# One load phase, transposed rows on chip, maxima in pairs, two banks for exponents: attention with experts on one core

## The chip, the cores and the metric

The kernel runs on 1 core of one Trainium2 chip. The metric is device time in microseconds (us); of several runs the median counts. Engines are called PE (TensorE), DVE (VectorE), ACT (ScalarE), POOL (GpSimd) and SP (SyncE, which only issues transfers here).

## What is computed

Rows `x` of 16 batches, 512 positions, 128 features. Each is normalised; attention with 16 heads of 8 and a layer of 16 experts both read the normalised rows; both results are added to `x`.

```python
xn = _layernorm(x, axis=-1)
x = x + _L0_attn_ref(xn, Wqkv, bqkv, Wout, bout) + _L0_ffn_ref(xn, router_w1, router_w2, w1, w2, w3)

# attention
q, k = apply_rope(q, k)
scores = jnp.einsum('bhqd,bhkd->bhqk', q, k) / math.sqrt(Hd)
probs = jax.nn.softmax(scores, axis=-1)
out = jnp.einsum('bhqk,bhkd->bhqd', probs, v)
...
# experts: each takes 32 positions of each batch
router_logits = jax.nn.silu(hidden_states @ router_w1) @ router_w2
expert_probs = jax.nn.softmax(router_logits.transpose(0, 2, 1), axis=-1)
expert_weights, token_indices = jax.lax.top_k(expert_probs, cap)
expert_inputs = jax.vmap(lambda h, i: h[i])(hidden_states, token_indices)
gate = jax.nn.silu(jnp.einsum('becd,edf->becf', expert_inputs, w1))
value = jnp.einsum('becd,edf->becf', expert_inputs, w2)
expert_out = jnp.einsum('becf,efd->becd', gate * value, w3)
weighted = expert_out * expert_weights[..., None]
```

## The kernel before

A loop of steps from -12 to 255 sets the order on all engines; each engine has its own copy of it and they meet at semaphores. Sixteen steps make a batch. In step s and for j = 0 to 3, PE computes

- one score tile of 128x512 for the maxima (`score_for_max`, L537) of twelve steps later (LEAD = 12). DVE reduces it to the maximum of each query (`maximum`, L870). Tiles rotate over the PSUM banks SM.
- from step 0 on, one score tile for the exponents (`score_for_exp`, L554), transposed, with two extra rows that subtract the maxima. ACT takes the exponent (L782) into `probsT`. Tiles rotate over the banks ST.

The two kinds of tiles use opposite halves of PE's rows (the scores are bf16 products of parts, 48 rows of a half), so one of each can run side by side. After j = 1 comes `times_v` (L566) of two steps ago: probabilities times values, four heads side by side, into one bank. At the end of a step stands at most one **task**, whose place is in the table `TASKS`; all tasks share one bank, `misc`, which is free again when `misc_free` counts up. Tasks are: `q`, `k`, `v` of a later batch (L513, L518; saved by ACT); `c`, the transposition of a half batch's maxima (L525; high part ACT, low part DVE, then SP moves them into `q_stack`); `o`, the output projection (L574; copied by ACT); `l`, router logits; `route`; and per expert `xe` (transposes gathered rows, copied by ACT), two `gate` (L631; tanh on ACT L767, then a product on DVE L936), two `value` (L631; a product on DVE L940) and two `y` (L637; half a bank copied by ACT L772). ACT handles the task of step s-1 in step s between exponent 0 and exponent 1; DVE handles it right behind the first maximum of the step. Every fourth step ACT also copies a finished group from times_v's bank to `oT` (L738).

Ahead of and during the steps below 0 each batch's rows are loaded (`load_x`), measured on DVE (`statistics`, L822), finished on POOL (`spread`), normalised (`layer_norm`, on ACT L696), turned on PE (`turn_row`, L476), copied (`save_xT`, L680) and run through the router's first product (`hidden_row` L488, `router_tanh` L686, `hidden` L814). `xn` has four buffers, so row b waits until row b-4 has been stored (`store_xn`). Turned rows of batches 0 to 3 stay in SBUF; the others are stored to DRAM and read back later. For each batch the parts of q and k go through DRAM into `q_stack` and `k_stack` (`store_parts`, `fill_stacks`). The search for the 32 largest per expert runs on DVE in eight pieces (`next_eight`, at the steps of `TOP_AT`); POOL then gathers rows (L1046), and the copy of x into the output (L439), which the experts' sums are added to, must be in place.

## Time and profile before

| | |
|---|---|
| median of 3 runs | 940.12 us (939.26 to 946.44) |
| profiled execution | 943.14 us, its span 941.3 us |
| PE busy | 805.4 us (86%) |
| DVE busy | 747.2 us (79%) |
| ACT busy | 689.6 us (73%) |
| POOL busy | 397.8 us (42%) |
| mean granted clock of PE | 0.94 of full |

Busy shares are over the whole span, in which the steps from 0 on begin at about 116 us. The chain that ended last runs 64% over PE, 13% over DVE, 7% over ACT and 6% over transfers.

### The profile page before, as it was taken

What the parts mean: (1) busy time and instruction counts of PE and PEld (TensorE: products, weight loads), DVE (VectorE), ACT (ScalarE), POOL (GpSimd) and SP (SyncE); (2) the same over time, 40 slices, a digit from 0 to 9 for tenths busy, and PEclk for the clock granted to TensorE, in tenths of its full rate; (3) what the DMA queues carried; (4) which work ended last, traced back from release to release, by engine and by line L of the source; (5) the groups of instructions that cost most, each with busy time, mean ns of one, the idle gap of its engine ahead of it and who ended that gap; (6) DMA issues with size and microseconds to landing.
All of it is one profiled execution on the core that took longest, in us unless ns stands there. A gap on an engine that the chain in (4) does not pass through costs nothing.

```text
span 941.3 us, 14743 instructions
## 1 busy us (share of the span) xinstructions
PE 805.4 (86%) x5034; PEld 234.6 (25%) x5034; DVE 747.2 (79%) x1307; ACT 689.6 (73%) x1365; POOL 397.8 (42%) x389
## 2 busy tenths in 40 slices
PE   4439477879999999999999999999999999999960
PEld 2103111122322222222222232323232222323210
DVE  6448578978988989898988898898988898898400
ACT  2228356667888788878887888878887878888870
POOL 4323000071547372727373644636372738244131
PEclk9559767899999999999999999999999999999995
DMA  6985814145293838374646455645656474632122
GB/s 180 211 179 174 224 40 131 39 122 96 53 184 61 175 61 173 72 157 77 154 81 158 78 139 93 151 68 137 98 136 97 123 129 115 111 55 28 36 32 36
DMA packets 97085, 105.10 MB, mean 112 GB/s; under 512 B 16741, under 2 KB 82790, under 8 KB 93670
## 3 DMA queue, kind: packets, MB, share of 16 engines
q1 hardware_dynamic: 77298, 91.56, 40.7%
q0 software_dynamic: 19712, 12.59, 10.9%
q8 instruction: 40, 0.66, 0.3%
q14 instruction: 35, 0.29, 0.1%
HBM read 56.93 MB, written 50.33 MB: 114 GB/s over the span
## 4 chain that ended last, share of the span: by engine, by line
PE 64%; DVE 13%; ACT 7%; DMA 6%; issue 5%; POOL 2%; SPq 2%; ACTq 0%; POOLq 0%
PE psum L566 21%; PE psum L537 15%; DVE mx L870 8%; PE psum L554 7%; PE psum L631 7%; ACT probsT L782 4%; PE psum L637 4%; PE psum L513 3%; DVE xn L936 2%; PE psum L574 2%; PE psum L518 2%; ACT xn L767 2%; DMA probsT<-in_L_attn_x_dram 1%; DMA xT_dram<-xT_row 1%; DMA stack_dram<-split 1%
## 5 line engine op out<-in xcount | busy, mean ns | idle before, releaser
L870 DVE TENSOR_REDUCE mx<-psum 128x1 f32<-128x512 f32 x1024 | 646.4, 682 | 87.3 <-PE psum L537 85.6
L782 ACT ACTIVATE probsT<-psum 128x512 f32<-128x512 f32 x1024 | 567.3, 600 | 156.1 <-PE psum L554 152.8
L537 PE MATMUL psum<-k_stack,q_stack 48*128 48x512 bf16 x1024 | 328.1, 392 | 45.1 <-DVE mx L870 41.4
L554 PE MATMUL psum<-q_stack,k_stack 50*128 50x512 bf16 x1024 | 323.5, 390 | 7.8 <-DVE rh L814 3.8
L566 PE MATMUL psum<-probsT,v_ones 128*32 128x512 f32 x2048 | 277.8, 614 | 8.7 <-ACT oT L738 7.8
L537 PEld LDWEIGHTS psum<-k_stack,q_stack 48*128 48x128 bf16 x1024 | 68.6, 94 | 403.9 <-DVE mx L870 376.7
L1022 POOL TENSOR_TENSOR full<-raw,consts 128x512 f32<-128x512 f32 x28 | 37.1, 1398 | 186.0 <-ACT raw L666 186.0
L1063 POOL DMA_INDIRECT out_dram<-xt,idx_all x64 | 101.4, 1584 | 19.4 <-issue 14.6
L631 PE MATMUL psum<-xn,w 128*128 128x512 f32 x128 | 72.7, 650 | 3.0 <-DVE xn L936 2.6
L554 PEld LDWEIGHTS psum<-q_stack,k_stack 50*128 50x128 bf16 x1024 | 65.9, 94 | 24.2 <-ACT probsT L782 17.3
L1046 POOL DMA_INDIRECT xg<-xn_rows,idx_all x64 | 62.6, 979 | 20.5 <-issue 18.2
L566 PEld LDWEIGHTS psum<-probsT,v_ones 128*32 128x32 f32 x2048 | 41.7, 108 | 99.1 <-issue 79.1
L1057 POOL TENSOR_TENSOR xt<-xt,w_all 128x512 f32<-128x512 f32 x16 | 16.6, 1035 | 102.8 <-ACT xt L772 99.4
L1076 POOL TENSOR_TENSOR att_sum<-att,bout_bv 128x512 f32<-128x512 f32 x16 | 20.3, 1268 | 85.8 <-ACT att L743 76.1
L1071 POOL TENSOR_TENSOR onorm<-num,rden_all 128x512 f32<-128x512 f32 x16 | 22.1, 1382 | 74.3 <-DMA rden_all<-rden_dram 74.2
L738 ACT COPY oT<-psum 128x512 f32<-128x512 f32 x64 | 38.0, 594 | 1.2 <-PE psum L566 1.2
L637 PE MATMUL psum<-w_sb,xt 128*128 128x128 f32 x256 | 37.1, 288 | 0.0
L881 DVE RECIPROCAL rden<-den 128x64 f32<-128x64 f32 x16 | 8.7, 544 | 35.0 <-DMA den<-o_dram 35.0
L637 PEld LDWEIGHTS psum<-w_sb,xt 128*128 128x128 f32 x256 | 31.0, 191 | 12.6 <-issue 7.9
L936 DVE SCALAR_TENSOR_TENSOR xn<-xn,psum 128x512 f32<-128x512 f32 x32 | 22.0, 688 | 14.6 <-ACT xn L767 14.6
L1029 POOL TENSOR_TENSOR rest<-full,split 128x512 f32<-128x512 f32 x28 | 33.0, 1245 | 0.0
L1035 POOL TENSOR_TENSOR split<-rest,split 128x512 bf16<-128x512 f32 x28 | 32.9, 1238 | 0.0
(101 smaller groups left out, 537.4 us busy)
## 6 DMA issues: line engine op xcount, KB each, us to landing
stack_dram<-split SPq DMA_DIRECT2D x32, 384.0 KB
q_stack<-stack_dram SPq DMA_DIRECT2D x32, 384.0 KB, 6.0
k_stack<-stack_dram SPq DMA_DIRECT2D x32, 384.0 KB, 9.9
stack_dram<-split SPq DMA_DIRECT2D x32, 256.0 KB
o_dram<-oT SPq DMA_DIRECT2D x256, 18.0 KB
xn_rows<-xn SPq DMA_DIRECT2D x16, 256.0 KB, 4.7
stack_dram<-split SPq DMA_DIRECT2D x32, 128.0 KB
out_dram<-in_L_attn_x_dram SPq DMA_DIRECT2D x16, 256.0 KB, 3.1
```

The lines of the kernel that those rows point to most:

```text
L537: nc.tensor.matmul(psum[:, SM[n % 3], :], q_stack[rows, b % SLOTS, a, m * P:(m + 1) * P], k_stack[rows, b % SLOTS, a, :], start=True, stop ...
L554: nc.tensor.matmul(psum[:, ST[m % 3], :], k_stack[rows, b % SLOTS, a, i * P:(i + 1) * P], q_stack[rows, b % SLOTS, a, :], start=True, stop ...
L566: last = nc.tensor.matmul(psum[32 * j:32 * j + 32, PV, :], v_ones[:, b % 2, i, head(g, j)[2], :], probsT[:, 4 * (step % 3) + j, :], start= ...
L631: nc.tensor.matmul(misc, w12[:, b % 2, n, f * P:(f + 1) * P], xe, start=True, stop=True).then_inc(misc_done, 1)
L637: last = nc.tensor.matmul(misc[:, t * P:(t + 1) * P], hT[:, f, t * P:(t + 1) * P], w3_sb[:, b % 2, f, :], start=(f == 0), stop=(f == NF - 1))
L738: nc.scalar.copy(oT[:, g % 2], psum[:, PV, :]).then_inc(oT_made, 1)
L782: nc.scalar.activation(probsT[:, 4 * (step % 3) + j, :], psum[:, ST[m % 3], :], ACT.Exp, scale=SCALE).then_inc(exp_done, 1)
L870: nc.vector.tensor_reduce(mx[:, chunk % 2, at:at + 1], psum[:, SM[n % 3], :], AX_X, ALU.max).then_inc(max_done, 1)
L936: nc.vector.scalar_tensor_tensor(gated, th, 1.0, misc, ALU.add, ALU.mult).then_inc(misc_free, 1)
L1022: op = nc.gpsimd.tensor_tensor(full[:, n], raw[:, n], emb, ALU.mult)
L1046: nc.gpsimd.indirect_dma_start(xg[:, b % 2, t, :], None, xn_rows, bass.IndirectOffsetOnAxis(ap=idx_all[:, b * T + t:b * T + t + 1], axis=0 ...
L1063: nc.gpsimd.indirect_dma_start(out_rows, bass.IndirectOffsetOnAxis(ap=idx_all[:, b * T + t:b * T + t + 1], axis=0), ys[:, t, :], None, com ...
```

## The change

- All sixteen rows of x are loaded ahead of any store. Turned rows of all batches stay in `xT` in SBUF; their way through DRAM is gone. To make room, buffers of late use share memory with early ones (`late`, `xg` in `lg`).
- One DVE instruction reduces two adjacent PSUM banks to two maxima (`maxima`). SM has four banks in place of three, ST two in place of three.
- The first two of eight heads of batch 0 are filled into the stacks apart, ahead of the rest, and PE waits only for them at its first score. Stores of normalised rows come behind both fills. PE turns rows 0 to 5 ahead of the first step.
- `hidden_row` is spread otherwise (two a step in the first four steps); `route` stands at step 16 in place of 21, the experts from 22 in place of 24, the searches two steps earlier. The copy of x to the output is issued in two of every three steps up to 22, and POOL waits for it ahead of the gather, not at step 0.

```diff
 SLOTS = 3
+HEADS_FIRST = 2
 LEAD = 12
...
-FFN_FROM = 24
+ROUTE = 16
+FFN_FROM = 22
...
-    at = {-9: ("q", 2), -8: ("k", 2), -6: ("v", 1)}
-    for g in range(4):
-        at[4 * g - 11] = ("l", g)
+    at = {-10: ("l", 0), -8: ("l", 1), -7: ("q", 2), -6: ("k", 2), -5: ("v", 1), -4: ("l", 2), -3: ("c", 0),
+          0: ("l", 3), ROUTE: ("route", 0)}
...
+def hidden_rows(step):
+
+    at = step + LEAD
+    return (2 * at, 2 * at + 1) if 0 <= at < 4 else (at + 4,) if 4 <= at < 12 else ()
...
-        xT = sb("xT", [P, 4, S])
-        xT_row = sb("xT_row", [P, 2, S])
+        xT = sb("xT", [P, B, S])
...
-        SM, ST, PV, MISC = (0, 1, 2), (3, 4, 5), 6, 7
+        SM, ST, PV, MISC = (1, 0, 3, 2), (4, 5), 6, 7
         misc = psum[:, MISC, :]
-        FIRST_Q, FIRST_K, TURN, HIDDEN, BIAS = (0, 2), (1, 5), (3, 4), (5, 6), 6
+        FIRST_Q, FIRST_K, TURN, HIDDEN, BIAS = (0, 2), (1, 3), 4, (5, 6), 6
...
-            for b in range(4, 8):
+            for b in range(4, B):
...
-                for n, stack in enumerate((q_stack, k_stack)):
-                    for r in range(2):
-                        sp.dma_start(
-                            stack[HALF * r:HALF * r + SCORE_ROWS, slot].rearrange("p a s -> p (a s)"),
-                            stack_dram[b % 2, n].rearrange("c (d r a) s -> r (c d) (a s)", r=2, a=8)[r]
-                        ).then_inc(stacks_in[slot], DMA)
+                for first, end in ((0, HEADS_FIRST), (HEADS_FIRST, 8)) if b == 0 else ((0, 8),):
+                    for n, stack in enumerate((q_stack, k_stack)):
+                        sp.wait_ge(split_out[n], 3 * DMA * (b + 1))
+                        for r in range(2):
+                            sp.dma_start(
+                                stack[HALF * r:HALF * r + SCORE_ROWS, slot, first:end],
+                                stack_dram[b % 2, n].rearrange("c (d r a) s -> r (c d) a s", r=2, a=8)[r][:, first:end]
+                            ).then_inc(stacks_in[slot] if end == 8 else head_in, DMA)
...
-            store_xn(0)
             store_parts(0)
             fill_stacks(0)
-            for b in range(8, 12):
-                load_x(b)
-            store_xn(1)
             store_parts(1)
             fill_stacks(1)
-            for b in range(12, B):
-                load_x(b)
-            store_xn(2)
-            store_xn(3)
+            for b in range(2):
+                store_xn(b)
             set_one_rows()
+            for b in range(2, 6):
+                store_xn(b)
 
             for step in range(-LEAD, LAST):
...
-                if step < 0:
-                    store_xn(step + LEAD + 4)
-                    store_xT(step + LEAD + 4)
-                if step == 3 - LEAD + 4:
+                if -LEAD <= step < 10 - LEAD:
+                    store_xn(step + LEAD + 6)
+                if step == 3:
                     store_parts(2)
+                elif step == 4:
                     fill_stacks(2)
-                if 0 <= step < 16:
-                    sp.dma_start(out_rows[step * S:(step + 1) * S], rows[step * S:(step + 1) * S]).then_inc(out_in, DMA)
+                if 0 <= step < 24 and step % 3 < 2:
+                    piece = rows[(2 * step + 2) // 3 * S:(2 * step + 5) // 3 * S]
+                    sp.dma_start(out_rows[(2 * step + 2) // 3 * S:(2 * step + 5) // 3 * S], piece).then_inc(out_in, DMA)
...
-                after(pe, xT_made, b - 1)
+                after(pe, xT_made, b)
...
+                if n == 0:
+                    pe.wait_ge(head_in, 4 * DMA)
+                if n == (16 if b == 0 else 64 * b):
                     pe.wait_ge(stacks_in[b % SLOTS], 4 * DMA * (b // SLOTS + 1))
-                after(pe, max_done, n - 2)
+                if j % 2 == 0:
+                    after(pe, max_done, n // 2 - 1)
                 rows = slice(HALF * r, HALF * r + SCORE_ROWS)
-                nc.tensor.matmul(psum[:, SM[n % 3], :], q_stack[rows, b % SLOTS, a, m * P:(m + 1) * P],
...
-                after(pe, exp_done, m - 2)
+                after(pe, exp_done, m - 1)
...
-                nc.tensor.matmul(psum[:, ST[m % 3], :], k_stack[rows, b % SLOTS, a, i * P:(i + 1) * P],
+                nc.tensor.matmul(psum[:, ST[m % 2], :], k_stack[rows, b % SLOTS, a, i * P:(i + 1) * P],
...
-            turn_row(2)
-            hidden_row(0)
-            turn_row(3)
-            hidden_row(1)
-            hidden_row(2)
+            for b in range(2, 6):
+                turn_row(b)
...
-                    elif j == 1:
-                        turn_row(step + LEAD + 4)
+                    elif j == 1 and step < 10 - LEAD:
+                        turn_row(step + LEAD + 6)
...
-                if step <= 0:
-                    hidden_row(step + LEAD + 3)
+                for b in hidden_rows(step):
+                    hidden_row(b)
...
-            layer_norm(2)
-            save_xT(2)
-            router_tanh(0)
-            layer_norm(3)
-            save_xT(3)
-            layer_norm(4)
-            router_tanh(1)
+            for b in range(2, 6):
+                layer_norm(b)
+                save_xT(b)
+            layer_norm(6)
...
-                    if j == 1 and step < 0:
-                        save_xT(step + LEAD + 4)
-                        if step < -1:
-                            layer_norm(step + LEAD + 5)
+                    if j == 1 and step < 10 - LEAD:
+                        save_xT(step + LEAD + 6)
+                        if step < 9 - LEAD:
...
-            def maximum(t, j):
+            def maxima(t, j):
                 n = 4 * t + j
-                _, r, a, m, chunk = score_tile(t, j)
+                _, r, a, m, chunk = score_tile(t, j + 1)
                 at = 16 * r + 4 * (a % 4) + m
-                dve.wait_ge(sm_done, n + 1)
-                nc.vector.tensor_reduce(mx[:, chunk % 2, at:at + 1], psum[:, SM[n % 3], :], AX_X, ALU.max
+                first = SM[(n + 1) % 4]
+                dve.wait_ge(sm_done, n + 2)
+                nc.vector.tensor_reduce(mx[:, chunk % 2, at:at + 17:16], psum[:, first:first + 2, :], AX_X, ALU.max
                                         ).then_inc(max_done, 1)
 
...
-            hidden(0)
-            hidden(1)
-            statistics(12, B)
...
-                    if step + LEAD < LAST:
-                        maximum(step + LEAD, j)
+                    if step + LEAD < LAST and j % 2 == 0:
+                        maxima(step + LEAD, j)
...
-                    if j == 2 and step <= 1:
-                        hidden(step + LEAD + 2)
+                    if j == 2:
+                        for b in hidden_rows(step - 1):
+                            hidden(b)
+                    if j == 3 and step < 4 - LEAD:
+                        statistics(step + LEAD + 12, step + LEAD + 13)
...
-                if step == 0:
-                    pool.wait_ge(out_in, DMA * B)
                 if name == "k":
                     split_qk(no)
                 elif name == "route":
+                    pool.wait_ge(out_in, DMA * B)
...
-TOP_AT = ((-3, -1, 1, 3, 5), (7, 9, 11, 13, 15))
+TOP_AT = ((-5, -3, -1, 1, 3), (5, 7, 9, 11, 13))
```

What this does to the order, at three places. First a step with a gate or value task behind it, **on PE**: L537 and L518 are scores for maxima, L554 and L535 scores for exponents, L566 and L547 times_v, L631 and L609 gate or value. Before:

```order
L537 MATMUL psum<-k_stack,q_stack 128x512 [waits max_done]
L554 MATMUL psum<-q_stack,k_stack 128x512 [waits exp_done]
L537 MATMUL psum<-k_stack,q_stack 128x512 [waits max_done]
L554 MATMUL psum<-q_stack,k_stack 128x512 [waits exp_done]
L566 MATMUL psum<-probsT,v_ones 32x512 [waits exp_done]
L566 MATMUL psum<-probsT,v_ones 32x512 x3
```

and changed, with the task ahead of it:

```order
L609 MATMUL psum<-xn,w 128x512 [waits misc_free]
L518 MATMUL psum<-k_stack,q_stack 128x512 [waits max_done]
L535 MATMUL psum<-q_stack,k_stack 128x512 [waits exp_done]
L518 MATMUL psum<-k_stack,q_stack 128x512
L535 MATMUL psum<-q_stack,k_stack 128x512 [waits exp_done]
L547 MATMUL psum<-probsT,v_ones 32x512 [waits oT_made,exp_done]
```

The order is the same; the second score for maxima has no wait of its own now. On **DVE**, around a gate (L936, L910) and a value (L940, L914), before:

```order
L936 SCALAR_TENSOR_TENSOR xn<-xn,psum 128x512 [waits th_made]
L870 TENSOR_REDUCE mx<-psum 128x1 [waits sm_done] x4
L940 SCALAR_TENSOR_TENSOR xt<-psum,xn 128x512 [waits misc_done]
L870 TENSOR_REDUCE mx<-psum 128x1 [waits sm_done] x8
L875 SCALAR_TENSOR_TENSOR cmax<-psum,cmax 32x128 [waits chi_made]
```

and changed:

```order
L910 SCALAR_TENSOR_TENSOR xn<-xn,psum 128x512 [waits th_made]
L844 TENSOR_REDUCE mx<-psum 128x2 [waits sm_done] x2
L914 SCALAR_TENSOR_TENSOR xt<-psum,xn 128x512 [waits misc_done]
L844 TENSOR_REDUCE mx<-psum 128x2 [waits sm_done] x2
L910 SCALAR_TENSOR_TENSOR xn<-xn,psum 128x512 [waits th_made]
```

A product on DVE now stands behind a reduction of two banks in its step, where it stood behind that of one. Second, the start **on SP**, behind the first loads. Before:

```order
L286 DMA probsT<-in_L_attn_x_dram 128x4x128 x4
L292 DMA xn_rows<-xn 128x4x128 [waits xn_made]
L338 DMA stack_dram<-split 128x3x512 [waits split_step]
```

and changed, from the second fill of the stacks on (L345 sets the two extra rows):

```order
L337 DMA q_stack<-stack_dram 48x4096 [waits split_out0]
L337 DMA q_stack<-stack_dram 48x4096
L337 DMA k_stack<-stack_dram 48x4096 [waits split_out1]
L337 DMA k_stack<-stack_dram 48x4096
L289 DMA xn_rows<-xn 128x4x128 [waits xn_made] x2
L345 DMA k_stack<-fill_dram 2x3x4096 x2
L289 DMA xn_rows<-xn 128x4x128 [waits xn_made] x7
```

The first store of normalised rows has moved from ahead of the first parts to behind the second fill. Third, the first gather **on POOL** (`xg` before, `lg` in the changed kernel, whose memory it shares). Before:

```order
L1035 TENSOR_TENSOR split<-rest,split 128x512 [waits split_step] x2
L1046 DMA xg<-xn_rows,idx_all 128x128 [waits xn_out2,xn_out1,xn_out3,xn_out0,misc_free]
L1046 DMA xg<-xn_rows,idx_all 128x128 x7
L1071 TENSOR_TENSOR onorm<-num,rden_all 128x512 [waits rden_in,num_in]
```

and changed:

```order
L1020 DMA lg<-xn_rows,idx_all 128x128 [waits xn_out1,xn_out2,xn_out0,xn_out3,misc_free,out_in]
L1020 DMA lg<-xn_rows,idx_all 128x128 x7
L996 TENSOR_TENSOR full<-raw,consts 128x512 [waits misc_free] x2
L1000 CAST split<-full 128x512 [waits split_out0,split_step]
```

The gather now waits for the copy of x (`out_in`) too, and the split of batch 3 stands behind it, not ahead.

## Rows read from the trace of the kernel before

**Rows 1.** Windows: busy us (x instructions) per engine, granted clock, share, GB/s
```profile
116.00:198.00 82.00, 66.83 (x363) 13.92 (x363) 70.88 (x133) 53.20 (x106) 7.46 (x9) 0.81 0.25 74
300.00:800.00 500.00, 479.31 (x3165) 138.02 (x3163) 446.16 (x734) 414.89 (x815) 266.42 (x240) 1.00 0.56 117
```
**Rows 2.** Window of the exponents alone (L782 on ACT)
```profile
300.00:800.00 500.00, 363.72 (x657) 1.00 0.56 117
```
**Rows 3.** Timeline of PE: start, us, engine, line, operation, tiles, count, idle before
```profile
307.17 0.39 PE L537 MATMUL psum<-k_stack,q_stack 48*128 48x512 bf16 x1
...
307.70 1.06 PE L566 MATMUL psum<-probsT,v_ones 128*32 128x512 f32 x8
...
308.71 0.60 PE L554 MATMUL psum<-q_stack,k_stack 50*128 50x512 bf16 x2
...
309.49 1.13 PE L631 MATMUL psum<-xn,w 128*128 128x512 f32 x2 [0.18 <-DVE xn L936]
310.55 0.39 PE L537 MATMUL psum<-k_stack,q_stack 48*128 48x512 bf16 x1
...
332.83 1.07 PE L566 MATMUL psum<-probsT,v_ones 128*32 128x512 f32 x8
...
335.32 1.07 PE L566 MATMUL psum<-probsT,v_ones 128*32 128x512 f32 x8
```
**Rows 4.** Timeline of ACT in the same step
```profile
307.62 0.60 ACT L782 ACTIVATE probsT<-psum 128x512 f32<-128x512 f32 x1 [0.51 <-PE psum L554]
308.12 0.59 ACT L767 ACTIVATE xn<-psum 128x512 f32<-128x512 f32 x1
308.60 1.65 ACT L782 ACTIVATE probsT<-psum 128x512 f32<-128x512 f32 x3
```
**Rows 5.** Timeline of DVE in the same step and the next
```profile
307.59 0.69 DVE L870 TENSOR_REDUCE mx<-psum 128x1 f32<-128x512 f32 x1 [0.30 <-PE psum L537]
308.74 0.69 DVE L936 SCALAR_TENSOR_TENSOR xn<-xn,psum 128x512 f32<-128x512 f32 x1 [0.46 <-ACT xn L767]
...
312.34 3.08 DVE L870 TENSOR_REDUCE mx<-psum 128x1 f32<-128x512 f32 x5
```
**Rows 6.** Timeline of ACT and PE in the last steps, without maxima
```profile
895.67 1.09 ACT L782 ACTIVATE probsT<-psum 128x512 f32<-128x512 f32 x2 [0.32 <-PE psum L554]
...
896.32 0.39 PE L554 MATMUL psum<-q_stack,k_stack 50*128 50x512 bf16 x1 [0.47 <-ACT probsT L782]
```
**Rows 7.** Groups by line: busy us, mean ns of one
```profile
L936 DVE SCALAR_TENSOR_TENSOR xn<-xn,psum 128x512 f32<-128x512 f32 x32 | 22.0, 688 | 14.6 <-ACT xn L767 14.6
...
L772 ACT COPY xt<-psum 128x256 f32<-128x256 f32 x32 | 11.8, 369 | 0.0
...
L875 DVE SCALAR_TENSOR_TENSOR cmax<-psum,cmax 32x128 bf16<-32x128 f32 x32 | 8.5, 265 | 2.2 <-ACT cmax L721 2.2
```
**Rows 8.** Waits from 300 to 800 us: total us, times, longest
```profile
PE psum L537 <- DVE mx L870: 10.1, 29, 0.8
```
**Rows 9.** The page's transfers: KB each, median us from issue to landing
```profile
q_stack<-stack_dram SPq DMA_DIRECT2D x32, 384.0 KB, 6.0
k_stack<-stack_dram SPq DMA_DIRECT2D x32, 384.0 KB, 9.9
...
out_dram<-in_L_attn_x_dram SPq DMA_DIRECT2D x16, 256.0 KB, 3.1
```
**Rows 10.** Timeline, first gather on POOL and first xe on PE
```profile
201.72 1.26 POOL L1046 DMA_INDIRECT xg<-xn_rows,idx_all  x1 [1.96 <-DVE w_all L921]
...
210.64 0.65 PE L624 MATMUL psum<-consts,xg 128*128 128x128 f32 x4 [3.43 <-DMA xg<-xn_rows,idx_all]
```
**Rows 11.** Timeline of the start, all engines
```profile
45.98 0.79 SPq L350 DMA_DIRECT2D q_stack<-stack_dram  x2
...
58.77 3.47 DVE L822 BATCH_NORM_STATS2 stats<-probsT 128x6 f32<-128x128 f32 x16 [15.41 <-DMA probsT<-in_L_attn_x_dram]
...
110.53 0.59 ACT L680 COPY xT_row<-psum 128x512 f32<-128x512 f32 x1 [11.59 <-DMA xT_dram<-xT_row]
...
116.31 0.76 PE L554 MATMUL psum<-q_stack,k_stack 50*128 50x512 bf16 x2
```

94 lines of the change are left out of this document (36 added, 58 removed).

## Prediction

> **What bounds the kernel now.** I read the windows first, then the timelines of each engine over the same few steps, then the waits. Over 300 to 800 us the window [rows 1] shows PE busy 479 of 500 us at a granted clock of 1.00 (the 2.4 GHz level), DVE 446 and ACT 415. The same stretch holds 657 exponents [rows 2]; four make a step, so a step takes 3.04 us, and DVE's 89% is close behind PE. On PE [rows 3] a step is rigid: group A (two tiles for maxima and two for exponents, run as pairs side by side) from 307.17 to 307.70 (0.53), times_v 1.00, group B 0.54 and a task of 1.06: 3.13 us. Without a task it is 2.49 (332.83 to 335.32). Call A's start time 0; group B starts at 1.53, its second pair 0.22 later (two matmuls take 0.60, one 0.39) at 1.75, the task at 2.07. An exponent starts 0.45 after its matmul (307.17, 307.62) [rows 3, 4]; the maximum 0.42 after (307.59) [rows 5]; a released PE starts 0.06 after the end of what it waited for (309.43, 309.49 behind the gate product [rows 3, 5]; 896.26, 896.32 behind an exponent [rows 6]). Before step 0 the bound is another: loads, stores and their queue.
>
> **Part 1, two banks for exponents in place of three.** Today a matmul for exponents waits for the exponent three back; then, two back. In the order ACT works, a task's copy or tanh stands between exponent 0 and exponent 1: 307.62, 308.12, 308.60 [rows 4]. Exponent 1 thus ends at 309.20, 2.03 after A. The last exponent tile of group B stands ready at 1.75 and today needs only exponent 0. With two banks it needs exponent 1: 2.03 + 0.06 = 2.09, a new wait of 0.33 on PE, which is the bound, with the task, the next step and everything later queued behind it. A half copy (0.37 [rows 7], 0.23 shorter) leaves 0.11; a step without an operation on ACT between, nothing.
>
> In a step that ends without a long PE task the next group A follows at once. Exponent 3 starts at 2.48 (2.54 behind a full operation) and ends at 3.08 (3.14). Today the second exponent tile of the next A needs exponent 2 (at three banks this wait shows in [rows 6]); then it needs exponent 3: 3.14 (3.20), and times_v 0.31 later at 3.45 (3.51). From times_v to times_v that is 2.92 (2.98) where it is 2.49 now: 0.43 (0.49) more. Where times_v waits for the copy to oT anyway, nothing is added.
>
> **Part 2, two maxima in one instruction.** No row shows a maximum over two banks. Its price is bounded by slopes: from 32x128 (265 ns) to 128x512 (688 ns) is 1.10 ns for each further element of a partition [rows 7]; the whole 0.69 of a single maximum [rows 5] over its 512 elements is 1.35. So 512 more cost 0.56 to 0.69, and a pair 1.25 to 1.38. On the other side a single back-to-back maximum already costs only 0.60 (five in 3.08 [rows 5]), so a pair that saves no more than the 0.09 between 0.69 and 0.60 twice costs 1.20. I take 1.22, between that and the slope's 1.25. Back to back (0.08 to 0.09 less) that is 1.14 against 1.20: 0.06 saved per pair, 512 pairs, 31 us of DVE time, hidden as long as PE is the bound. What isn't hidden is where it stands. DVE's products for gates and values now come behind the pair: it can start when the second tile is in, 0.42 + 0.22 = 0.64, so the product starts at 0.64 + 1.14 = 1.78, ends at 2.47, and PE's next task, which needs the same bank, starts at 2.53 and not at 2.07. That is 0.46 after a value, where today there is no wait, and 0.21 after a gate, where today's is 0.25 (309.49 against 309.24). With the pair at 1.38 each is 0.16 more, over 47 such steps 8 us.
>
> The Trainium skill has a rule on this (Perfetto Trace Analysis, "Optimizing Scalar/DVE Operations"): DVE pays about 125 ns per instruction on PSUM, so grouping helps a saturated engine, but where the engine only causes bubbles on another, breaking instructions up may finish work sooner. By its price, an estimate, 512 removed instructions would be 64 us of DVE and not 31; its second half is the one for a kernel whose PE is the busiest, as here.
>
> **The sum for steps 22 to 243** (222 steps; kinds counted from the schedule of the changed kernel). Ending in a long PE task: 35 steps with a full operation on ACT between exponents x 0.33 = 11.6; 23 behind a value x 0.46 = 10.6; 24 behind a gate x 0.21 = 5.0; 15 with a half copy x 0.11 = 1.7; 48 others nothing. Ending light: 27 with the transposition of maxima, all behind a full operation, x 0.49 = 13.2; 16 with xe, whose 0.6 hides part, x 0.26 = 4.2; 21 x 0.43 and 4 x 0.49 without a task = 11.0; 9 behind oT nothing. Together +57. Against it stand PE's waits for maxima, 10.1 us in 500 [rows 8], 14 over these steps: four banks and lighter DVE take most away, -12. Net **+45**, bounds +20 (half of the exponent waits swallowed by waits of today) and +70 (the dear pair, no credit).
>
> **Steps 244 to 255** have no maxima; six light ones x 0.45 = **+3**.
>
> **Route and first gather.** Route goes from step 21 to 16 and xe from 24 to 22, which alone would end today's stall of 3.4 us at 210.64. But GpSimd's wait for all 16 pieces of the x copy moves from step 0 to ahead of the gather, and the pieces end at SP's step 22, behind the move of the maxima of step 20; today they end at step 15. From the start of step 21: 2.1 until those maxima are written, 1.2 for their two transfers' issue, 1.2 for two pieces, 3.1 to land [rows 9]: 7.6. From the first gather to xe is 8.9 now (201.72 to 210.64 [rows 10]): 16.5. PE gets there at 2.9 + 2.1 = 5.0. A stall of 11.5 in place of 3.4: **+8** (0 to +12). GpSimd's split of batch 3 queues behind it, some 10 us; SP waits for it at step 24, but the stacks are due at step 36 only.
>
> **The start.** Two stalls go: DVE's 15.4 for x of rows 8 to 15 (statistics from 58.77 for 3.47, and only then maxima, at 62.2) and ACT's 11.6 for the store of the transposed rows, until 110.53 [rows 11]. What is late next: PE now turns rows 2 to 5 ahead of the first score. Row 4 is normalised into the buffer of row 0, so it waits for row 0's store, and SP, which issues that today ahead of the first stack, now does so behind both fills of the stacks. The second fill began at 45.98; without the eight loads between (2 MB, some 10 us at the 200 GB/s of this stretch on the page, half of it ahead of this fill) 41; its reads land 6 to 10 us later [rows 9], the store behind them: 50. Rows 4 and 5 then need normalising, turning and copying one behind the other, some 3.5 each: first score near 57, with maxima at once, against 62.2. From there today takes 54 us to the first exponents (116.31), 42.5 without the stall. The twelve steps gain: four statistics moved in (3.5), one more search for eight (2.1), two hidden rows that stood ahead (1.4), and in four steps two hidden rows each, where the second product waits on PE -> maxima -> product -> PE within the step, about 2 a step (8): 57.5. 57 + 57.5 = 114.5 to 116: **-1**. Bounds: -25 (row 0's store lands with the first fill and the chains overlap) and +6. Steps 0 to 21 keep their pace, which the low clock (0.81 over 116 to 198 us [rows 1]) and the searches set more than any bank, less the one search moved ahead: **-2**.
>
> **Result.** 45 + 3 + 8 - 1 - 2 = +53 on the profiled execution's 943.1: 996. That execution is 3.0 above the median of its runs, 940.1, so 993. A measurement tells about 1% from no change, here 9 us.
>
> **Rivals.**
> (a) *The start pays.* The steady part as above, but rows 4 and 5 aren't held and the first exponents come at 90: 25 less, 968. For it: both removed stalls are plain. Against: the buffer's wait in the code. 0.15.
> (b) *DVE was the real bound* (faster). If PE's rhythm only follows DVE, each pair gives its 0.06 back, 31 us, and the start its 27: 885. It decides if no exponent ends later than 1.69 after A in a step with an operation on ACT, so that two banks never hold PE. For it: 89% busy, and waits for maxima that are the longest list. Against: 10.1 us in 500 is all of them that left PE idle, and 308.60 is a measured start. 0.14.
> (c) *The clock falls.* PE becomes idle 10% more; the 22 steps from 116.31 to 198 took 82 us at 0.81 [rows 1, 11], 3.73 a step and not 3.04. Fifty steps of that pace are 35 more: 1028. Against: 895 to 897 shows waits of 0.47 in steps of 2.4 [rows 6], where the clock stays up. 0.10.
> (d) *The waits cancel.* Half the exponent waits fall where PE waits today, the start saves 25: 940 to 950, no change. 0.06.
> (e) The change doesn't do what it says: a reduction over two banks that costs twice a single, 1.38. Then DVE gains nothing, and the sum is 8 more: 1001, inside the forecast's case.
>
> **Chances and range.** Forecast 0.55, (a) 0.15, (b) 0.14, (c) 0.10, (d) 0.06. Faster by over 1%: 0.14 plus a little of (d), 0.15; within 1%: 0.06; slower: 0.79. Held are the forecast, (a), (d) and the cheaper half of (c), with little lost at the ends: 930 to 1030.
>
> **What the profile after would show.** The reduction at 1.20 to 1.38 us. PE waits for exponents, now nearly absent, as the largest item, about 0.33 each behind steps with an operation on ACT; PE waits for DVE's products up to 0.46; waits for maxima near none; a step of 3.2 to 3.3 us and PE's busy share near 90%. First exponents at 114 to 117 us, first score at 55 to 60, held by the turn of row 4 or 5. A stall of about 11 us at the first xe. Wrong would be: exponents in step 50 to 200 at 3.04 us a step or less (then part 1 fails), first exponents before 100 (then the start's chain), or a granted clock under 0.95 in the steady part (then (c)).

## The result, and the profile after

The changed kernel takes 1000.8 us, median of 4 runs (996.4 to 1003.8); the kernel before, on the same chip, 941.1 (939.3 to 946.4). The ratio is 1.062, 95% interval [1.058, 1.065]: 6% slower. The forecast was 993, range 930 to 1030. The profiled execution took 1000.78, its span 998.9, against 943.14 and 941.3.

The windows of the changed kernel, all instructions and then the exponents alone (columns as in [rows 1, 2]):

```profile
116.00:198.00 82.00, 66.33 (x365) 14.48 (x365) 71.05 (x97) 52.56 (x104) 0.00 (x0) 0.88 0.37 103
300.00:800.00 500.00, 485.27 (x2949) 137.47 (x2947) 400.32 (x378) 393.12 (x762) 249.66 (x225) 1.00 0.50 104
800.00:1000.00 200.00, 164.25 (x982) 48.26 (x980) 109.50 (x106) 133.52 (x259) 64.92 (x52) 0.91 0.32 57
...
300.00:800.00 500.00, 344.25 (x614) 1.00 0.50 104
```

In the same 500 us stand 614 exponents and not 657: 3.26 us a step and not 3.04, at a granted clock of 1.00 in both. DVE is busy 400 in place of 446, yet PE's busy time rose from 479 to 485. That is the row that misleads: PE is no fuller, it does 6.5% less. The timeline of PE over two steps, the first behind a gate and the second behind a q, shows why:

```profile
402.12 1.06 PE L547 MATMUL psum<-probsT,v_ones 128*32 128x512 f32 x8
403.12 0.39 PE L518 MATMUL psum<-k_stack,q_stack 48*128 48x512 bf16 x1
403.12 0.39 PE L535 MATMUL psum<-q_stack,k_stack 50*128 50x512 bf16 x1
403.35 0.38 PE L518 MATMUL psum<-k_stack,q_stack 48*128 48x512 bf16 x1
403.67 0.39 PE L535 MATMUL psum<-q_stack,k_stack 50*128 50x512 bf16 x1
404.19 1.10 PE L491 MATMUL psum<-xT,wqk 128*128 128x512 f32 x2
...
405.76 1.06 PE L547 MATMUL psum<-probsT,v_ones 128*32 128x512 f32 x8
406.76 0.39 PE L518 MATMUL psum<-k_stack,q_stack 48*128 48x512 bf16 x1
...
407.40 0.39 PE L535 MATMUL psum<-q_stack,k_stack 50*128 50x512 bf16 x1
407.72 1.12 PE L491 MATMUL psum<-xT,wqk 128*128 128x512 f32 x2
...
409.31 1.07 PE L547 MATMUL psum<-probsT,v_ones 128*32 128x512 f32 x8
```

ACT in the same steps, and DVE and PE 17 us later, in a step behind a value:

```profile
402.04 0.60 ACT L754 ACTIVATE probsT<-psum 128x512 f32<-128x512 f32 x1 [0.51 <-PE psum L535]
402.53 0.59 ACT L739 ACTIVATE xn<-psum 128x512 f32<-128x512 f32 x1
403.01 1.68 ACT L754 ACTIVATE probsT<-psum 128x512 f32<-128x512 f32 x3
...
406.17 0.68 ACT L644 ACTIVATE raw<-psum,bqk 128x512 f32<-128x512 f32 x1
...
419.24 1.23 DVE L844 TENSOR_REDUCE mx<-psum 128x2 f32<-128x1024 f32 x1 [0.53 <-PE psum L518]
420.38 0.68 DVE L914 SCALAR_TENSOR_TENSOR xt<-psum,xn 128x512 f32<-128x512 f32 x1
...
419.13 1.06 PE L547 MATMUL psum<-probsT,v_ones 128*32 128x512 f32 x8
...
421.11 1.13 PE L609 MATMUL psum<-xn,w 128*128 128x512 f32 x2 [0.38 <-DVE xt L914]
422.17 0.39 PE L518 MATMUL psum<-k_stack,q_stack 48*128 48x512 bf16 x1
...
422.71 1.06 PE L547 MATMUL psum<-probsT,v_ones 128*32 128x512 f32 x8
```

In group B the second pair of tiles is torn apart: its maxima tile starts at 403.35, its exponent tile only at 403.67, when exponent 1 is done. ACT could start that exponent only at 403.01, because the tanh of 402.53 stood ahead. In [rows 3] the two run together (x2, 0.60). But 403.67 lies inside the 0.38 of the row ahead, so PE has no idle time there that a list of waits on PE could hold; the wait stands on the weight load (PEld). In the next step the copy for q (0.68) stands ahead, and the tile comes at 407.40. At 420.38 DVE's product for a value starts behind a pair of maxima; PE idles 0.38 at 421.11 for it, and that step takes 419.13 to 422.71, 3.58.

Waits from 300 to 800 us (total us, times, longest), to be held against [rows 8]:

```profile
PEld psum L535 <- ACT probsT L754: 65.2, 161, 0.8
...
PE psum L535 <- ACT probsT L754: 3.9, 16, 0.4
PE psum L615 <- DVE xt L914: 2.6, 7, 0.4
```

and the page's group of the reduction:

```profile
L844 DVE TENSOR_REDUCE mx<-psum 128x2 f32<-128x1024 f32 x512 | 619.0, 1222 | 205.6 <-PE psum L518 204.6
```

PE's own list has no wait for maxima any more, 10.1 before. The start and the first gather (beside [rows 10, 11]):

```profile
50.40 1.65 ACT L671 ACTIVATE xn<-probsT,shift,rstd 128x128 f32<-128x128 f32 x4 [22.50 <-DMA xn_rows<-xn]
...
56.48 0.61 PE L518 MATMUL psum<-k_stack,q_stack 48*128 48x512 bf16 x2
...
64.06 0.61 PE L518 MATMUL psum<-k_stack,q_stack 48*128 48x512 bf16 x2
...
67.84 3.35 PE L469 MATMUL psum<-xT,rw_sb 128*128 128x512 f32 x4 [2.16 <-DVE late L787]
71.12 0.61 PE L518 MATMUL psum<-k_stack,q_stack 48*128 48x512 bf16 x2
...
120.58 0.60 ACT L754 ACTIVATE probsT<-psum 128x512 f32<-128x512 f32 x1 [5.22 <-PE psum L535]
...
204.12 1.25 POOL L1020 DMA_INDIRECT lg<-xn_rows,idx_all  x1 [96.73 <-DMA out_dram<-in_L_attn_x_dram]
...
211.12 1.11 PE L602 MATMUL psum<-consts,lg 128*128 128x128 f32 x4 [9.06 <-DMA lg<-xn_rows,idx_all]
...
213.13 1.93 PE L547 MATMUL psum<-probsT,v_ones 128*32 128x512 f32 x8
```

Row 4 is normalised when row 0's store has landed; the gather starts when the last pieces of x have; behind its stall times_v takes 1.93 in place of 1.06, at a granted clock of 0.50 from 211 to 215 us, the lower of the two levels (1.2 and 2.4 GHz).

**Stages.** Each kernel has 1024 exponents. Their starts on ACT, counted off (several in one row spread evenly), cut an execution at step 0, 24 and 244 and at the last exponent:

| kernel | first exponent | 0 to 24 | 24 to 244 | 244 to last | ratio to before, 95% |
|---|---|---|---|---|---|
| before | 116.9 | 88.6 | 675.8 | 31.2 | 1 |
| changed | 120.6 | 96.5 | 715.3 | 37.9 | 1.0619 [1.0584, 1.0654] |
| e1 banks 3 and 3, single | 117.5 | 93.8 | 669.8 | 32.5 | 1.0035 [1.0012, 1.0057] |
| e2 banks 3 and 2, single | 118.6 | 98.9 | 703.3 | 35.6 | 1.0499 [1.0464, 1.0533] |
| e3 banks 4 and 2, single | 112.5 | 95.9 | 700.4 | 36.8 | 1.0425 [1.0392, 1.0458] |
| e4 late task on ACT | 118.6 | 96.0 | 710.5 | 36.6 | 1.0576 [1.0555, 1.0597] |
| e5 late but for gates | 116.7 | 97.6 | 703.6 | 36.7 | 1.0513 [1.0449, 1.0577] |
| e6 early stores | 100.5 | 93.7 | 715.3 | 37.8 | 1.0419 [1.0374, 1.0463] |
| e7 one hidden row a step | 114.2 | 93.6 | 715.3 | 36.9 | 1.0515 [1.0472, 1.0558] |
| e8 early copy of x | 118.8 | 86.7 | 715.3 | 36.8 | 1.0512 [1.0450, 1.0574] |
| e9 value's product first | 119.3 | 100.2 | 704.8 | 35.7 | 1.0524 [1.0474, 1.0573] |
| e10 e1, e6, e7 and e8 together | 95.8 | 81.9 | 669.8 | 31.2 | 0.9632 [0.9585, 0.9680] |
| e11 pairs split at products | 119.7 | 96.8 | 701.9 | 36.8 | 1.0454 [1.0408, 1.0500] |

The stage of 220 steps is the same to 0.1 us in four kernels that share its code, so its differences can be read to a fraction of a us; the start scatters by some 4 us from execution to execution, and the last stage, again in four kernels that share its code, by 1.1 (36.8 to 37.9). "Less" below, for a whole kernel, is the difference of the ratios to the changed kernel's, times 940 us. By the two intervals such a difference is good to some 4 to 7 us, so where it is 10 or less the argument rests on the stages.

### The profile page after: what moved, and what is told of

Same layout as the page of the kernel before. It is cut to its first block, busy times and chain, and to the rows that moved or that the text cites. A ratio compares the mean times of both kernels' runs of the same rounds, so it can differ in the third digit from the quotient of the medians.

```text
span 998.9 us, 14189 instructions
## 1 busy us (share of the span) xinstructions
PE 864.0 (86%) x5034; PEld 249.6 (25%) x5034; DVE 719.1 (72%) x795; ACT 698.5 (70%) x1365; POOL 399.0 (40%) x389
## 4 chain that ended last, share of the span: by engine, by line
PE 67%; DVE 16%; issue 6%; ACT 5%; DMA 4%; SPq 1%; POOL 1%; ACTq 0%; DVEq 0%; POOLq 0%
PE psum L547 19%; PE psum L518 16%; PE psum L535 11%; DVE mx L844 10%; PE psum L609 7%; PE psum L615 3%; ACT probsT L754 3%; PE psum L491 3%; PE psum L555 2%; PE psum L469 2%; PE psum L496 1%; DVE xt L914 1%; DMA stack_dram<-split 1%; DVE xn L910 1%; DMA xn_rows<-xn 1%
## 5 line engine op out<-in xcount | busy, mean ns | idle before, releaser
L844 DVE TENSOR_REDUCE mx<-psum 128x2 f32<-128x1024 f32 x512 | 619.0, 1222 | 205.6 <-PE psum L518 204.6
L535 PE MATMUL psum<-q_stack,k_stack 50*128 50x512 bf16 x1024 | 347.3, 390 | 13.4 <-ACT probsT L754 10.7
L518 PE MATMUL psum<-k_stack,q_stack 48*128 48x512 bf16 x1024 | 314.7, 389 | 10.3 <-DVE mx L844 9.8
L547 PE MATMUL psum<-probsT,v_ones 128*32 128x512 f32 x2048 | 277.1, 613 | 4.0 <-ACT oT L710 3.8
L518 PEld LDWEIGHTS psum<-k_stack,q_stack 48*128 48x128 bf16 x1024 | 62.3, 94 | 322.3 <-issue 243.8
L535 PEld LDWEIGHTS psum<-q_stack,k_stack 50*128 50x128 bf16 x1024 | 74.9, 93 | 137.0 <-ACT probsT L754 125.7
L1020 POOL DMA_INDIRECT lg<-xn_rows,idx_all x64 | 62.7, 980 | 115.2 <-DMA out_dram<-in_L_attn_x_dram 96.7
L609 PE MATMUL psum<-xn,w 128*128 128x512 f32 x128 | 72.0, 644 | 4.8 <-DVE xt L914 3.4
L1031 POOL TENSOR_TENSOR xt<-xt,w_all 128x512 f32<-128x512 f32 x16 | 16.6, 1036 | 122.3 <-ACT xt L744 118.8
L547 PEld LDWEIGHTS psum<-probsT,v_ones 128*32 128x32 f32 x2048 | 41.4, 108 | 95.1 <-issue 93.6
L1045 POOL TENSOR_TENSOR late<-late 128x512 f32<-128x512 f32 x16 | 22.1, 1380 | 92.5 <-DMA late<-rden_dram 92.5
L1050 POOL TENSOR_TENSOR late<-late,bout_bv 128x512 f32<-128x512 f32 x16 | 20.2, 1266 | 94.1 <-ACT late L715 81.3
L458 PE MATMUL psum<-consts,xn 128*128 128x128 f32 x64 | 13.5, 346 | 37.3 <-ACT xn L671 33.0
L710 ACT COPY oT<-psum 128x512 f32<-128x512 f32 x64 | 37.8, 591 | 1.2 <-PE psum L547 1.2
L671 ACT ACTIVATE xn<-probsT,shift,rstd 128x128 f32<-128x128 f32 x48 | 19.8, 484 | 22.5 <-DMA xn_rows<-xn 22.5
L615 PEld LDWEIGHTS psum<-w_sb,xt 128*128 128x128 f32 x256 | 31.0, 191 | 15.6 <-DVE xt L914 7.5
L555 PE MATMUL psum<-wo,late 128*128 128x128 f32 x128 | 20.2, 306 | 15.8 <-POOL late L1045 14.0
```

The costliest lines, as they stand in the source:

```text
L518: nc.tensor.matmul(psum[:, SM[n % 4], :], q_stack[rows, b % SLOTS, a, m * P:(m + 1) * P], k_stack[rows, b % SLOTS, a, :], start=True, stop ...
L535: nc.tensor.matmul(psum[:, ST[m % 2], :], k_stack[rows, b % SLOTS, a, i * P:(i + 1) * P], q_stack[rows, b % SLOTS, a, :], start=True, stop ...
L547: last = nc.tensor.matmul(psum[32 * j:32 * j + 32, PV, :], v_ones[:, b % 2, i, head(g, j)[2], :], probsT[:, 4 * (step % 3) + j, :], start= ...
L555: last = nc.tensor.matmul(misc[:, t * P:(t + 1) * P], onorm[:, t * P:(t + 1) * P], wo[:], start=True, stop=True)
L609: nc.tensor.matmul(misc, w12[:, b % 2, n, f * P:(f + 1) * P], xe, start=True, stop=True).then_inc(misc_done, 1)
L615: last = nc.tensor.matmul(misc[:, t * P:(t + 1) * P], hT[:, f, t * P:(t + 1) * P], w3_sb[:, b % 2, f, :], start=(f == 0), stop=(f == NF - 1))
```

## The experiments

All start from the changed kernel. e1 undoes the banks and the pairs at once, e10 four parts; e7 sets the router's logits to other steps too, with the hidden rows; the others change one thing.

**e1: the banks and the single maxima of before.**

```diff
-        SM, ST, PV, MISC = (1, 0, 3, 2), (4, 5), 6, 7
+        SM, ST, PV, MISC = (0, 1, 2), (3, 4, 5), 6, 7
...
-                after(pe, exp_done, m - 1)
+                after(pe, exp_done, m - 2)
...
-                nc.vector.tensor_reduce(mx[:, chunk % 2, at:at + 17:16], psum[:, first:first + 2, :], AX_X, ALU.max
+                nc.vector.tensor_reduce(mx[:, chunk % 2, at:at + 1], psum[:, SM[n % 3], :], AX_X, ALU.max
```

> The changed kernel with the banks and the maxima of the kernel before (three banks and one maximum an instruction, three banks for exponents); its start, its route and the whole rest stay. Theory (the bank parts cost 57 - 12 in the steady steps and 3 at the end, and the start and the route the remainder): 48 us under the changed kernel, 953 us, a step of 3.04 us in the steady part, and the remaining 12 us over the kernel before come from start, route and clock. Rival (the step is longer for another reason that came with the change, such as where rows are read from or the schedule from step 22 on): within 10 us of the changed kernel's 1001, step still above 3.2 us.

Measured 943.5 us: 55 less and not 48, 45.5 of it in steps 24 to 244 and 5.4 behind them. Nearly the whole loss is the banks and the pair; where rows are read from costs nothing, as e1 reads them as the changed kernel does. Only 0.35% over the kernel before remains for start, route and the rest. The step of 3.04 is back.

**e2: two banks for exponents alone; e3: a fourth bank for maxima beside them.** Both have single maxima; e2 leaves bank 3 unused. The lines are the difference of e2 to e1; e3 has `SM` as the changed kernel.

```diff
-        SM, ST, PV, MISC = (0, 1, 2), (3, 4, 5), 6, 7
+        SM, ST, PV, MISC = (0, 1, 2), (4, 5), 6, 7
...
-                after(pe, exp_done, m - 2)
+                after(pe, exp_done, m - 1)
```

> Three banks and single maxima as in the kernel before, but two banks for exponents (the eighth bank is used by nothing): part 1 of the prediction alone. Theory: the waits of PE for exponents cost 42 us in steps 22 to 243 and 3 behind them over the run with three banks, so 998 us, a step of 3.23 us; products of DVE are not late. Rival (half of these waits fall where PE waits for a maximum anyway): 975 to 980. Rival (the pair was the cost): within 5 us of the run with three and three banks, 953.

> Four banks for maxima, but one maximum an instruction, and two banks for exponents: the changed kernel with the pair undone. Theory: the products for values and gates are no longer behind a pair, 10.6 + 5.0 us less than the changed kernel, so 985 us; against the run with three banks for maxima the fourth gives back the credit of 12 us. Rival (DVE's saved time matters more than where it stands): slower than the changed kernel, by up to the 31 us of DVE time that pairs save. Rival (nothing hangs on DVE any more, the exponents' wait covers it): within 3 us of 1001.

e2 took 986.0 us, e3 977.5, which is 18 less than the changed kernel where 16 were expected. In steps 24 to 244 the third bank's loss costs 33.5 (703.3 against 669.8), the fourth bank for maxima gives back 2.9, and the pairs cost 14.9 (715.3 against 700.4). So the exponents' waits are the main cost, and the pair the second. Of the 42 us expected for the exponents' waits 8 are missing. The waits of PE for maxima point to where they went, from 300 to 800 us, first of e1, then of e2:

```profile
PE psum L517 <- DVE mx L844: 10.6, 28, 0.8
```
```profile
PE psum L517 <- DVE mx L842: 4.2, 13, 0.4
```

With two banks for exponents PE comes later to its maxima tiles and no longer waits for them: 6.4 us in 500 less, 8.6 over 222 steps of 3.04. The new wait has swallowed part of the old; the part on the prediction shows in which steps.

**e4: the task behind exponent 1 on ACT; e5: the same, but a gate's tanh stays ahead.**

```diff
-                    if j == 0:
+                    if j == (1 if step >= 0 else 0):
                         task(step - 1)
```
```diff
-                    if j == 0:
+                    if j == (0 if step < 0 or TASKS.get(step - 1, ("-",))[0][0] == "g" else 1):
                         task(step - 1)
```

> The changed kernel with one thing moved: from step 0 on ACT does the task's copy or tanh behind exponent 1 in place of ahead of it. Theory (exponent 1 is late by exactly this operation, and PE's last exponent tile waits for it): the 0.33 and 0.11 us waits of the steps with an operation between go, 11.6 + 1.7 us, and 0.06 in each of 47 light steps, 3 more: 985 us, and PE's list of waits for exponents loses its first half. Rival (the later tanh or copy makes the task's successor late, DVE's product in gates above all, since it stands behind the pair at 1.78 and the tanh then ends at about 1.6): gains under 3 us or a loss up to 10. Rival (two banks hold PE even with no operation between, since what counts is ACT's whole chain): within 3 us of 1001.

> As the run with the late task on ACT, but the tanh of a gate stays ahead of exponent 1. That run's step behind a gate took 3.93 us (398.36 to 402.29) where the changed kernel's takes 3.64 (402.12 to 405.76), since the product then waits for the tanh; its step behind a value took 3.22 where the changed kernel's takes 3.55. Theory (both follow the order on ACT alone): 32 gates get their 0.29 back, 9 us less than the late run, so about 13 us under the changed kernel. Rival (the exponents 2 and 3 are pushed back by the late operation, and PE pays in the next step): no more than 6 us under the changed kernel.

e4 took 993.1 us, 4 less and not 16 (4.8 in the stage); e5 988.2, 10 less (11.7 in the stage). PE in e4, a step behind a gate and one behind a q, and DVE in the first:

```profile
398.36 1.07 PE L547 MATMUL psum<-probsT,v_ones 128*32 128x512 f32 x8
...
400.72 1.10 PE L491 MATMUL psum<-xT,wqk 128*128 128x512 f32 x2 [0.76 <-DVE xn L910]
...
402.29 1.06 PE L547 MATMUL psum<-probsT,v_ones 128*32 128x512 f32 x8
403.29 0.39 PE L518 MATMUL psum<-k_stack,q_stack 48*128 48x512 bf16 x1
403.29 0.60 PE L535 MATMUL psum<-q_stack,k_stack 50*128 50x512 bf16 x2
...
405.51 1.06 PE L547 MATMUL psum<-probsT,v_ones 128*32 128x512 f32 x8
...
399.88 0.69 DVE L910 SCALAR_TENSOR_TENSOR xn<-xn,psum 128x512 f32<-128x512 f32 x1 [0.19 <-ACT xn L739]
```

Behind q's copy the two exponent tiles run together again (403.29, x2) and the step is 3.22, where the changed kernel's takes 3.55 (405.76 to 409.31): the mechanism holds. The expectation of e5 calls this a step behind a value; it is one behind a q. Behind a gate DVE now waits for the late tanh, and the step grows from 3.64 to 3.93, as e4's first rival says. e5 keeps that one order and is 6.9 below e4 in the stage, not 9: of its gates 24, not 32, have a long task of PE behind them. It gets back 11.7 of the 13.3 that the prediction gives for full and half operations on ACT.

**e9: the product of a value ahead of the pair; e11: every product between two single maxima.**

```diff
+                    first = TASKS.get(step - 1, ("-",))[0][:-1] == "value"
+                    if j == 0 and first:
+                        task(step - 1)
                     if step + LEAD < LAST and j % 2 == 0:
                         maxima(step + LEAD, j)
-                    if j == 0:
+                    if j == 0 and not first:
                         task(step - 1)
```
```diff
+                    apart_here = TASKS.get(step - 1, ("-",))[0][:-1] in ("gate", "value")
+                    if step + LEAD < LAST and j < 2 and apart_here:
+                        one_maximum(step + LEAD, j)
-                    if step + LEAD < LAST and j % 2 == 0:
+                    elif step + LEAD < LAST and j % 2 == 0:
                         maxima(step + LEAD, j)
```

> The changed kernel with DVE's product of a value set ahead of the step's first pair of maxima; the product of a gate stays behind it. Theory (the pair costs by its place: at 421.11 us PE waits 0.38 for the product behind the pair, and a step behind a value takes 3.58 in place of some 3.3): the 23 long steps behind a value get 0.3 to 0.46 back, 7 to 10 us less, half of what the pair's undoing gave (20). Rival (the pair's coarse release of its banks costs, so a pair that starts 0.45 later makes PE wait for maxima instead): within 3 us, with longer waits for maxima. Rival (the pair costs through the start, where PE, maxima and hidden product follow one another): within 3 us, and no new waits.

> The changed kernel, but in steps where DVE has a product of a gate or a value to do, the first pair of maxima is two single ones and the product stands between them, as in the run with single maxima; all other pairs stay, and four banks and two for exponents stay. Theory (a pair costs by what stands behind it, and nothing else): all of the 20 us come back that the undoing of every pair gave, 978 to 983 on this scale, and since DVE keeps most of its saved time it is no slower than the run with single maxima. Value ahead of the pair alone gave 9. Rival (part of the 20 is the later release of two banks at once, or pairs in the lead steps): 9 to 14 us back, 984 to 989.

e9 took 991.1 us, 9 less (10.5 in the stage); e11 984.8, 15.5 less (13.4 in the stage, where the undoing of all pairs gave 14.9). What a pair costs is its place ahead of a product. Of the 1.5 that remain in the stage 1.2 stand in 16 steps, those behind a transposition of maxima with a long task at their end: 3.16 in e3, 3.24 on average in the changed kernel and in e11. DVE's low part of the maxima still stands behind a pair there, and frees the same bank; that this is the cause isn't shown by a run of its own. The first exponents of e3, 7 us ahead of e11's, aren't explained. The 15.5 lie between the theory (20) and its rival (9 to 14), and 984.8 us is inside the rival's 984 to 989; it is the stage that decides for the theory.

**e6, e7, e8: three places of the start and the route.**

```diff
+            store_xn(0)
+            store_xn(1)
             store_parts(0)
             fill_stacks(0)
+            store_xn(2)
+            store_xn(3)
             store_parts(1)
+            store_xn(4)
+            store_xn(5)
             fill_stacks(1)
```
```diff
...
-    return (2 * at, 2 * at + 1) if 0 <= at < 4 else (at + 4,) if 4 <= at < 12 else ()
+    return (at + 3,) if 0 <= at < 10 else (13, 14) if at == 10 else (15,) if at == 11 else ()
...
```
```diff
-                if 0 <= step < 24 and step % 3 < 2:
...
+                if 0 <= step < 16:
...
```

> The changed kernel with SP's stores of the normalised rows 0 to 5 taken out from behind the second fill of the stacks: rows 0 and 1 ahead of the first parts, 2 and 3 behind the first fill, 4 and 5 ahead of the second fill. Theory (row 4's normalising at 50.40 us waits 22.5 us for row 0's store and for nothing else): it starts near 28, the first score comes at 34 to 38 in place of 56.5, and most of it reaches the first exponents: 15 to 20 us less in all. Rival (the first fill of the stacks lands late, or the second one's parts): first score at 45 or later, 10 us less. Rival (DVE's and PE's chains in the steps -12 to -1 wait for later rows and stores): first score early, but first exponents less than 5 us earlier.

> The changed kernel with the hidden rows and the logits set as in the kernel before: rows 0 to 2 ahead of the first score, then one a step (one step with two), logits of a group every four steps. Theory (the second of two hidden rows in a step waits on PE, maxima, product and PE in turn, about 2 us a step in four steps): steps -12 to -8 take some 5 us in place of 7, 8 us less at the first exponents, 6 to 9 us in all. Rival (these steps are long because DVE, ACT and the half clock set them, whatever the number of hidden rows): within 3 us of the changed kernel.

> The changed kernel with the copy of x to out in whole rows, one a step in steps 0 to 15, as in the kernel before; route, its wait and the rest stay. Theory (GpSimd's first gather waits at 204.12 for the last pieces, issued at 200.14): the gather starts behind route at about 188, PE's stall of 9.1 us ahead of the first xe goes with the half clock behind it, 9 to 11 us less. Rival (the route's own chain or the free bank holds xe): 3 to 5 us less. Rival (the pieces crowd steps 0 to 15): no gain, the steps there 0.5 us longer.

e6 took 978.6 us (19 less), e7 988.4 (10 less), e8 987.8 (10 less): about what each theory had. ACT and PE in e6:

```profile
28.87 1.65 ACT L673 ACTIVATE xn<-probsT,shift,rstd 128x128 f32<-128x128 f32 x4 [0.71 <-POOL shift L987]
...
34.95 0.61 PE L520 MATMUL psum<-k_stack,q_stack 48*128 48x512 bf16 x2
```

Row 4 no longer waits 22.5 but 0.7, the first score comes 21.5 us earlier and the first exponent 20.1. In e7 a hidden row takes its step alone; PE there:

```profile
59.99 0.61 PE L518 MATMUL psum<-k_stack,q_stack 48*128 48x512 bf16 x2
60.53 2.07 PE L469 MATMUL psum<-xT,rw_sb 128*128 128x512 f32 x2
...
64.12 0.61 PE L518 MATMUL psum<-k_stack,q_stack 48*128 48x512 bf16 x2
```

One row's step takes 4.1 us (59.99 to 64.12), where the changed kernel's with two rows takes 7.1 (64.06 to 71.12). The first exponent comes 6.4 earlier, not 8, and only 2.5 earlier than in the earliest execution with the changed kernel's start and pairs (e5, 116.7). POOL and PE in e8:

```profile
185.38 1.25 POOL L1019 DMA_INDIRECT lg<-xn_rows,idx_all  x1 [79.34 <-DVE w_all L894]
...
200.98 0.66 PE L601 MATMUL psum<-consts,lg 128*128 128x128 f32 x4
201.57 0.39 PE L517 MATMUL psum<-k_stack,q_stack 48*128 48x512 bf16 x1
```

The gather starts 19 us earlier, xe finds its rows, and 9.8 us go from steps 0 to 24. Steps 22 and 23 take 6.1 in place of 16.7 (times_v to times_v): 10.6 less, the stall of 9.1 and the low clock behind it. Steps 6 to 8 take 1.6 more, at a granted clock of 0.67 from 147 to 151 us where the changed kernel has 1.00. e7, whose pieces of x are those of the changed kernel, has such a dip too (0.52 in the same 4 us), so the dip can't be laid to the rival's crowding.

**e10: e1, e6, e7 and e8 together.**

> The four undone parts together: banks and single maxima as before (three and three), stores of rows 0 to 5 early, hidden rows one a step, x copied to out in steps 0 to 15; x loaded first and the transposed rows on chip stay as changed. Theory (the parts add up, each in its own stretch): against the changed kernel 57 + 19 + 9 + 10 = 95 us less, so some 903 where the kernel before has 939, 4% faster than it; first exponents near 90. Rival (early stores and single hidden rows shorten the same chain, or the bound in the start moves to the second fill and q's copies): 910 to 920. Rival (with the start short, low clock comes earlier and lasts): 920 or more.

Measured 908.6 us, 0.963 of the kernel before [0.959, 0.968] and 93 less than the changed one, where the parts add up to 94. It beats both: 21 us earlier at the first exponent, 6.7 less in steps 0 to 24, 6.0 less behind. The first exponent came at 95.8, not near 90. The 20.1 of e6 and the 6.4 of e7 off 120.6 would be 94.1; the 1.7 between is less than the scatter, so no overlap of the two is shown.

## Why the prediction was right, and where its steps were not

The sign, the size (+53 forecast, +57.6 in the profiled executions) and the main mechanism were right; the size in part because misses cancelled. By its own terms:

| term | forecast | measured | from |
|---|---|---|---|
| steps 22 to 243, net | +45 | +45.5 | changed less e1, 24 to 244 |
| of it, waits for exponents | +41.7 | +33.5 | e2 less e1 |
| of it, products behind pairs | +15.6 | +14.9 | changed less e3 |
| of it, credit for maxima | -12 | -2.9 | e3 less e2 |
| steps behind them | +3 | +6.7 | changed less before |
| route and first gather | +8 | +3.8 | 9.8 (e8) less 6.0 (before less e1) |
| start | -1 | +3.7 | first exponents |
| steps 0 to 21 | -2 | -1.9 | e8 less before |

**Right.** The reduction over two banks costs 1.222, as taken; the product waits behind it; two banks hold PE by ACT's order (e4's steps behind q). The price for values, 10.6, measured 10.5. The first score came at 56.48 (57), held by row 4.

**The waits for exponents, by kinds of step** (from one times_v to the next, e2 less e1):

| steps | forecast | measured |
|---|---|---|
| long task, full operation on ACT | 11.6 | 11.5 |
| long task, half copy | 1.7 | 1.7 |
| long task, behind a gate | 0 | 1.6 |
| long task, others | 0 | -0.3 |
| transposition of maxima | 13.2 | 12.2 |
| xe | 4.2 | 2.2 |
| no task | 11.0 | 4.6 |

The 11.6 was right in its sum by luck: taken was 0.33 for every step, and behind q and k it is 0.41, behind xe 0.16. Behind gates the bank's 1.6 and the pair's 3.2 (changed less e3) are 4.8 together, where the prediction has 5.0 for the pair alone. The miss is in the light steps.

**Wrong: the credit.** "Four banks and lighter DVE take most away" named the wrong cause. The waits for maxima went, but two banks for exponents had already hidden most of them (e2), so the term belonged inside part 1; in the sum the two errors of 8 and 9 cancelled. I had costed light steps from a step that was held by nothing (2.49), while others of before are held by maxima. One of e1, behind a gate and without a task:

```profile
403.06 1.07 PE L548 MATMUL psum<-probsT,v_ones 128*32 128x512 f32 x8
...
405.45 0.39 PE L517 MATMUL psum<-k_stack,q_stack 48*128 48x512 bf16 x1 [0.78 <-DVE mx L844]
...
406.37 1.06 PE L548 MATMUL psum<-probsT,v_ones 128*32 128x512 f32 x8
```

These eight steps take 3.27 to 3.31 in e1 and in e2, so the third bank's loss costs nothing there. With a fourth bank for maxima (e3) they take 2.91 to 2.94, and that is the whole of its 2.9 us. Six light steps behind a value take 2.91 in all three.

**Wrong: PE's busy share.** Near 90% was forecast for the steady part, and 97% read. Waits of up to a third of a us between matmuls of 0.39 lie inside modelled ends. Whoever had taken the share as the test would have thrown out a right mechanism; exponents per stretch are the test.

**Wrong: the start.** "-1" missed by 4.7. From first score to first exponent were 64 us and not 57.5. The wait of about 2 us for a hidden product was there four times (2.16 to 2.26), but three of the four pairs of hidden rows also take 3.35 to 3.78 on PE at that stretch's clock (0.50 to 0.66 granted), where one row takes 1.1 to 2.1. e7 gives 2.5 to 6.4 of it back at the first exponent. Executions with the same start and pairs had it at 116.7 to 120.6, so part of the miss is scatter.

**Mis-sized: the gather.** The chain is as forecast: the gather starts 7.7 behind the start of step 21 (196.43; 7.6 forecast), PE is at xe after 5.6 (5.0). But the rows are there 7.0 later and not 8.9, so the stall was 9.1 and not 11.5. Both stalls had also been priced without the low clock behind them: 9.1 costs 10.6 (e8), and 3.4 in the kernel before costs 5.1, as its steps 24 and 25 take 10.9 and such steps elsewhere in it 5.8. The 6.0 of before less e1 in that stage hold this 5.1; the rest isn't traced to one cause, since the change also sets the experts' tasks to other steps there. The -2 for steps 0 to 21 was met (-1.9) with the 1.6 of e8's low clock in it, so in part by luck.

**Mis-sized: the end.** 3.1 of the 6.7 are the exponents' banks (e2 less e1), as forecast. 1.3 is also in e1, but not in e10 (31.2), whose code there is e1's, so it is scatter. The other 2.3 are open, with 1.1 of scatter in them.

**Rivals.** (a) didn't come, and e6 shows what stood in its way: with row 4 freed the first exponent is at 100.5. (b) fell: DVE's busy time went from 446 to 400 and the step got longer. (c) fell, the steady clock stays at 1.00. (d) fell as a whole, though a fifth of the exponent waits, not half, does fall where PE waited before. (e) the reduction isn't at its dear end.

The rule that the prediction takes from the Trainium skill (Perfetto Trace Analysis, "Optimizing Scalar/DVE Operations") has two halves. Grouping saved, from e3 to the changed kernel, 2.73 - 2.61 = 0.12 us of DVE a step with two pairs in it (429.5 us over 629 exponents against 400.3 over 614): 0.06 a pair and not the page's 0.125. By single durations it is 0.14 (twice 0.682 less 1.222), but back to back the maxima overlap. Its second half, that breaking instructions up may let work finish sooner where the engine only holds others up, is borne out by e11: 15.5 us gained by splitting pairs.

## What to carry to other kernels

Count a buffer's depth against the work of other kinds that stands between two of its uses in the consumer's order, not against the consumer's busy share: ACT was 83% busy and still a third bank was worth 33 us. Before grouping instructions of an engine that doesn't bound, look for what stands behind them and who waits for it; split the group there. In a long start, ask of each transfer moved back in a queue which buffer it frees: here two removed stalls (27 us) brought nothing at the first exponent until the stores were issued early again.
